# Attention projections of all segments made in the routing, two segments at a time, with fewer attention quarters there

**Profile.** The page is one execution under the profiler, slowest core; times in us unless marked ns, Lnnn a source line. Parts: engine busy times, 40 slices in busy tenths (PEclk is TensorE's granted clock), DMA queues, the critical chain, the costliest instruction groups (busy, mean ns, idle before and its releaser), DMA issues.

```text
span 357.5 us, 9569 instructions
## 1 busy us (share of the span) xinstructions
PE 299.7 (84%) x2712; PEld 219.0 (61%) x2712; DVE 239.1 (67%) x1092; ACT 242.0 (68%) x837; POOL 187.8 (53%) x253
## 2 busy tenths in 40 slices
PE   0578598766867778999999999999999999999850
PEld 0456486554655455767677777677777777676530
DVE  3587868899797863567576676767667576675620
ACT  2545768978778243777878776868687777778810
POOL 8500475765657750245444545464554767475670
PEclk9998768999899865999999999999999999999995
DMA  5999982222312224566666766555665899584302
GB/s 174 339 313 245 323 311 91 87 94 77 106 60 105 105 93 119 148 193 204 175 202 185 210 185 177 165 165 159 174 171 155 195 225 225 165 218 128 84 1 29
DMA packets 59136, 58.80 MB, mean 164 GB/s; under 512 B 9559, under 2 KB 54727, under 8 KB 59084
## 3 DMA queue, kind: packets, MB, share of 16 engines
q1 hardware_dynamic: 49260, 39.19, 39.2%
q0 software_dynamic: 9824, 19.00, 17.7%
HBM read 34.93 MB, written 27.41 MB: 174 GB/s over the span
## 4 chain that ended last, share of the span: by engine, by line
PE 57%; DVE 19%; ACT 10%; issue 8%; POOL 1%; SPq 1%; DMA 1%; DVEq 0%; POOLq 0%; ACTq 0%
PE Y L1001 9%; PE X L988 6%; PE X L978 5%; PE B L1069 5%; PE S L1046 5%; PE Y L1056 5%; DVE probs L652 5%; PE B L1021 4%; PE B L1081 4%; ACT probs L813 3%; PE B L1024 3%; ACT xn L765 3%; ACT qT L802 2%; PE Y L998 2%; DVE st L473 2%
## 5 line engine op out<-in xcount | busy, mean ns | idle before, releaser
L450 POOL DMA_INDIRECT out<-xin,sidx x96 | 95.1, 991 | 94.5 <-issue 94.5
L813 ACT ACTIVATE probs<-probs,nmax 128x128 f32<-128x128 f32 x256 | 99.8, 395 | 23.4 <-DVE nmax L652 23.4
L423 POOL DMA_INDIRECT rows<-xin,pos_i x64 | 61.8, 966 | 52.1 <-DMA rows<-pad 22.5
L652 DVE CUSTOM_DVE_ANT_0 probs<-S,causal 128x128 f32<-128x128 f32 x256 | 58.5, 283 | 21.7 <-PE S L1046 20.0
L788 ACT ACTIVATE xT<-X 128x512 f32<-128x512 f32 x48 | 28.7, 597 | 36.1 <-PE X L978 35.4
L813 ACT ACTIVATION_READ_ACCUMULATOR probs<-probs,nmax 128x1 f32 x256 | 49.6, 194 | 0.0
L1001 PE MATMUL Y<-w_now,hT 128*128 128x512 f32 x96 | 49.1, 592 | 0.0
L988 PEld LDWEIGHTS X<-xT,xin 128*64 128x64 f32 x384 | 20.0, 136 | 29.0 <-ACT xT L788 22.7
L619 DVE TENSOR_SCALAR xin<-xin 128x256 f32<-128x256 f32 x96 | 37.3, 429 | 0.0
L628 DVE SCALAR_TENSOR_TENSOR xin<-Y,xin 128x512 f32<-128x512 f32 x48 | 32.7, 681 | 5.3 <-PE Y L1001 5.0
L988 PE MATMUL X<-xT,xin 128*64 128x128 f32 x384 | 31.6, 285 | 0.0
(11 more groups left out here) (152 smaller groups left out, 575.6 us busy)
## 6 DMA issues: line engine op xcount, KB each, us to landing
xin<-rows SPq DMA_DIRECT2D x96, 129.5 KB
xin<-in_x SPq DMA_DIRECT2D x16, 512.0 KB, 9.2
xin<-in_w SPq DMA_DIRECT2D x96, 64.0 KB
w_now<-in_w SPq DMA_DIRECT2D x96, 64.0 KB
rows<-pad SPq DMA_DIRECT2D x2, 2072.0 KB, 19.9
out<-xin,sidx POOLq DMA_INDIRECT x96, 3.0
rows<-xin,pos_i POOLq DMA_INDIRECT x64
out<-att POOLq DMA_DIRECT2D x2, 512.0 KB
```

The source lines that it names most:

```text
L423: pool.indirect_dma_start(out=rows[:, :], out_offset=bass.IndirectOffsetOnAxis(ap=pos_i[:, n:n + 1], axis=0), in_=xin[:, k, r, :], in_offs ...
L450: pool.indirect_dma_start(out=out_rows[:, :], out_offset=bass.IndirectOffsetOnAxis(ap=sidx[:, s, t:t + 1], axis=0), in_=yb[:, s, t, :], in ...
L652: last = dve.tensor_tensor_reduce(probs[:, 4 * j + m, :], S[j][:, m * P:(m + 1) * P], causal[:, :], 1.0, HIGH, ALU.add, ALU.min, nmax[:, h ...
L813: last = act.activation(probs[:, 4 * j + m, :], probs[:, 4 * j + m, :], ACT.Exp, scale=-1.0, bias=nmax[:, h:h + 1], accum_out=psum[:, i % ...
```

**Timings so far.**

| what | value |
|---|---|
| time, median of 3 runs | 357.85 us (353.74 to 362.15) |
| time of the profiled execution | 359.33 us |
| its span in the trace | 357.5 us |
| busy PE (matmul) | 299.7 us, 84% |
| busy DVE / ACT / POOL | 239.1 / 242.0 / 187.8 us |
| chain that ended last | PE 57%, DVE 19%, ACT 10%, issue 8% |

**Reference program.**

```python
xn = layernorm(x)                                   # x: 4 x 2048 x 256
x + attention(xn) + ffn(xn)

def attention(xn):      # every 4th row of each stretch of 512: 16 segments of 128 rows
    xi = xn.reshape(b, s, 512, c)[:, :, 0::4, :]
    qkv = einsum('bsmc,ec->bsme', xi, w_in) + b_in  # 256 -> 3 x 256
    q, k, v = split(qkv, 3)                         # 16 heads of 16
    p = softmax(where(causal, q @ k.T / 4, -1e9))
    return zeros.at[every 4th row].set((p @ v) @ w_out.T + b_out)

def ffn(xn):            # 8192 rows, 32 experts
    e = argmax(xn @ router_w.T + router_b)
    return relu(relu(xn @ w1[e] + b1[e]) @ w2[e] + b2[e])
```

**Modification.**

- Queries, values and keys are made for two segments at a time, in the routing: queries and values in the even slots, keys in the odd ones, the last pair just behind slot 15. All pass through B, one after the other.
- They are kept: queries over the half of xTa whose transposed rows no longer are needed, keys over the other half, values in att (which later takes the attention's output). ScalarE copies queries and values out of PSUM, VectorE the keys. The block form of a segment's keys (kblk) and its padded values (v) are made from these copies, one segment ahead.
- Attention's quarters start in slot 11 in place of slot 1. Five of them stand in slots 11 to 15, one behind those, three in the gap, and 57 in the 48 pairs of the expert loop, so that nine pairs hold two. Two remain in the tail.
- The fourth parameter, WIDE, from which quarter on the probabilities are turned in a bank of their own, goes from 18 to 12, and three additions of finished segments move by one or two pairs.

```diff
-QUARTERS = {s: s - 2 for s in range(1, NSEG)}
-LAST_RANKS = 14
-GAP = [15, 16, 17]
-QUARTERS.update({NSEG + n: 18 + n for n in range(NPAIR)})
+FIRST = 11
+QUARTERS = {s: s - FIRST for s in range(FIRST, NSEG)}
+LAST_RANKS = NSEG - FIRST
+GAP = [LAST_RANKS + 1, LAST_RANKS + 2, LAST_RANKS + 3]
 TAIL = [66, 67]
-ADDED_AT = {30: (0, 4), 32: (4, 8), 34: (8, 11), 38: (11, 13), 42: (13, 14)}
-WIDE = 18
+LEFT = list(range(GAP[-1] + 1, TAIL[0]))
+LEFT_AT = {n: LEFT[n * len(LEFT) // NPAIR:(n + 1) * len(LEFT) // NPAIR] for n in range(NPAIR)}
+ADDED_AT = {30: (0, 4), 32: (4, 8), 35: (8, 11), 40: (11, 13), 44: (13, 14)}
+WIDE = 12
...
 # VectorE
+            def keys_out(m):
+                dve.wait_ge(k_psum, m + 1)
+                dve.tensor_copy(xTa[:, 2 * m:2 * m + 2, 0, :, :].rearrange("p i g n -> p g i n"),
+                                B[:, :].rearrange("p (g i n) -> p g i n", g=C, i=2)).then_inc(k_done, 1)
             def keys_values(i):
-                dve.wait_ge(kv_psum, i + 1)
+                dve.wait_ge(k_done, i // 2 + 1)
...
 # ScalarE
+            def queries_out(m):
+                act.wait_ge(q_psum, m + 1)
+                for g in range(C):
+                    last = act.activation(xTa[:, 2 * m:2 * m + 2, 1, g, :],
+                                          B[:, g * 2 * P:(g + 1) * 2 * P].rearrange("p (i n) -> p i n", i=2),
+                                          ACT.Identity, scale=-DH ** -0.5, bias=q_bias[:, g:g + 1])
                 last.then_inc(q_done, 1)
+            def values_out(m):
+                act.wait_ge(v_psum, m + 1)
+                act.activation(att[:, 2 * m:2 * m + 2, :].rearrange("p i d -> p (i d)"), B[:, :], ACT.Copy)\
+                    .then_inc(v_done, 1)
...
 # ScalarE, a slot
+                if s % 2 == 0 and s >= 2:
+                    queries_out(s // 2 - 1)
                 logits_out(s)
                 if s + 1 < NSEG:
                     normalise1(s + 1)
+                if s % 2 == 0 and s >= 2:
+                    values_out(s // 2 - 1)
...
 # TensorE
+            def projected(to, m, at):
                 for g in range(C):
                     for c in range(C):
+                        last = pe.matmul(to[:, g * 2 * P:(g + 1) * 2 * P].rearrange("p (i n) -> p i n", i=2),
+                                         w_in_s[:, c, at + g * P:at + (g + 1) * P], xTa[:, 2 * m:2 * m + 2, 0, c, :],
+                                         start=(c == 0), stop=(c == C - 1))
+                return last
+            def values(m):
+                pe.wait_ge(q_done, m + 1)
+                for i in range(2 * m, 2 * m + 2):
+                    for c in range(C):
+                        last = pe.matmul(B[:, (i - 2 * m) * D:(i - 2 * m + 1) * D], xTa[:, i, 0, c, :],
+                                         w_in_s[:, c, 2 * D:3 * D], start=(c == 0), stop=(c == C - 1))
+                last.then_inc(v_psum, 1)
...
 # TensorE, a slot: turn_x1(s), then
+                if s % 2 == 0 and s >= 2:
+                    queries(s // 2 - 1)
                 if s == 3:
                     biases()
+                if s % 2 == 1 and s >= 3:
+                    keys((s - 3) // 2)
                 if a is not None:
                     turn(a)
                     begin(a)
                 logits(s)
+                if s % 2 == 0 and s >= 2:
+                    values(s // 2 - 1)
                 if a is not None:
                     step_on(a)
...
 # TensorE, expert loop
             for n in range(NPAIR):
-                a = QUARTERS[NSEG + n]
+                a = LEFT_AT[n][0]
                 turn_x2(n)
                 turn(a)
...
                 step_on(a)
+                for a in LEFT_AT[n][1:]:
+                    quarter(a)
```

More of the change, by code:

```diff
@@ L145, in build @@
         hT = sb("hT", [P, P])
-        qT = sb("qT", [P, C, P])
         kblk = sb("kblk", [P, C, 2, P])
@@ L244, in build @@
         q_bias_done = sem("q_bias_done")
-        kv_psum = sem("kv_psum")
+        v_psum = sem("v_psum")
+        v_done = sem("v_done")
+        k_psum = sem("k_psum")
+        k_done = sem("k_done")
         kv_done = sem("kv_done")
@@ L635, in keys_values @@
                 for c in range(C):
-                    dve.scalar_tensor_tensor(kblk[:, c, :, :], B[:, c * P:(c + 1) * P][:, None, :].broadcast_to([P, 2, P]),
+                    dve.scalar_tensor_tensor(kblk[:, c, :, :], xTa[:, i, 0, c, :][:, None, :].broadcast_to([P, 2, P]),
                                              b_qk_s[:, C + c:C + c + 1], heads2[:, :, None].broadcast_to([P, 2, P]),
                                              ALU.add, ALU.mult)
+                dve.wait_ge(v_done, i // 2 + 1)
                 if i >= 2:
@@ L641, in keys_values @@
                 dve.tensor_copy(v[:, i % 2, :, :, 0:DH],
-                                B[:, D:2 * D].rearrange("p (h e d) -> p h e d", e=2, d=DH)).then_inc(kv_done, 1)
+                                att[:, i, :].rearrange("p (h e d) -> p h e d", e=2, d=DH)).then_inc(kv_done, 1)
             def maxima(i, j):
@@ L678, in drain @@
                 i, q = a // 4, a % 4
-                if q == 0 and i < NSEG:
-                    keys_values(i)
                 if q == 3 and i >= 1:
                     bias_out(i - 1)
+                if q == 3 and i + 1 < NSEG:
+                    keys_values(i + 1)
             def soften(a):
@@ L725, in _ @@
                     stats(s + 3)
+                if s % 2 == 1 and s >= 3:
+                    keys_out((s - 3) // 2)
+                if s == FIRST - 1:
+                    keys_values(0)
                 if soon_ranks(s) is not None:
@@ L730, in _ @@
             place(len(BATCHES) - 1)
+            keys_out(NSEG // 2 - 1)
             metadata(GAP[0])
@@ L735, in _ @@
             for n in range(NPAIR):
-                quarter(QUARTERS[NSEG + n])
+                quarter(LEFT_AT[n][0])
                 if n + 1 < NPAIR:
@@ L840, in turn @@
                     turn_probs((a - 2) // 4, (a - 2) % 4)
-            def begin(a):
-                if a % 4 == 0 and a // 4 < NSEG:
-                    queries(a // 4)
             def quarter(a):
@@ L848, in quarter @@
                 turn(a)
-                begin(a)
                 soften(a, 1)
@@ L874, in _ @@
                     normalise1(s + 1)
+                if s % 2 == 0 and s >= 2:
+                    values_out(s // 2 - 1)
                 if a is not None:
                     soften(a, 1)
+            queries_out(NSEG // 2 - 1)
             quarter(LAST_RANKS)
+            values_out(NSEG // 2 - 1)
             for a in GAP:
@@ L885, in _ @@
                 soften(a, 0)
-                begin(a)
                 hidden(n)
                 soften(a, 1)
+                for a in LEFT_AT[n][1:]:
+                    turn(a)
+                    soften(a, 0)
+                    soften(a, 1)
             for a in TAIL:
@@ L1006, in biases @@
                 pe.wait_ge(q_done, 1)
+                pe.wait_ge(v_done, 1)
                 for c in range(C):
@@ L1028, in queries @@
-            def queries(i):
-                pe.wait_ge(kv_done, i + 1)
[L1030 to L1037, removed]
+                        last = pe.matmul(to[:, g * 2 * P:(g + 1) * 2 * P].rearrange("p (i n) -> p i n", i=2),
+                                         w_in_s[:, c, at + g * P:at + (g + 1) * P], xTa[:, 2 * m:2 * m + 2, 0, c, :],
+                                         start=(c == 0), stop=(c == C - 1))
@@ new lines, in projected, with queries @@
+                return last
+            def queries(m):
+                pe.wait_ge(xTa_done, 2 * m + 2)
+                if m == 0:
+                    pe.wait_ge(w_attn_in, 32)
+                else:
+                    pe.wait_ge(k_done, m)
+                projected(B, m, 0).then_inc(q_psum, 1)
+            def values(m):
[5 more added lines that the diff above has]
+                last.then_inc(v_psum, 1)
@@ L1038, in scores, with keys @@
+            def keys(m):
+                pe.wait_ge(v_done, m + 1)
+                if m == 0:
+                    pe.wait_ge(bias_done, 1)
+                projected(B, m, D).then_inc(k_psum, 1)
+            def scores(i, js):
+                pe.wait_ge(q_done, i // 2 + 1)
+                pe.wait_ge(kv_done, i + 1)
                 if wide(i):
@@ L1045, in scores @@
                         group = slice(32 * j, 32 * j + 32)
-                        last = pe.matmul(S[j][:, c * D:(c + 1) * D], qT[group, c, :],
+                        last = pe.matmul(S[j][:, c * D:(c + 1) * D], xTa[group, i, 1, c, :],
                                          kblk[group, c, :, :].rearrange("p e n -> p (e n)"), start=True, stop=True)
@@ L1061, in attend @@
                 pe.wait_ge(rinv_done, i + 1)
-                if i + 1 < NSEG:
-                    pe.wait_ge(q_done, i + 2)
+                if i == 0:
+                    pe.wait_ge(k_done, NSEG // 2)
                 else:
@@ L1101, in step_on @@
```

(5 more changed lines are left out.)

**Estimate beforehand.** It took the expert loop as bound by TensorE and the routing by a chain with no engine full; 358 us, minus 10 in the loop, plus 1 in routing and gap, gave 349 us, range 338 to 360.

**Effect.** The kernel now needs 7.8% more time.

The changed kernel took 384.56 us (median of 4 runs, 383.1 to 387.91), the kernel before 356.1 us on the same chip: 1.078 times as long, 95% interval 1.072 to 1.085. The profiled execution took 387.91 us, its span is 386.2 us, 28.7 us more than before; it is the slowest of the four, whose spans go from 381.4 us.

What follows compares the result with a forecast made beforehand.

Steps and rivals of the forecast that it cites:

- nine second quarters in the loop: Expert loop: nine more quarters add 11 us of TensorE work, and pairs with two quarters give back 7 us, 0.8 each.
- the projections were to give the loop 28 us: Expert loop: query, key and value matmuls leaving it shorten it one for one, 2.6 us a segment, 28 us for 11.
- nine slots of the routing were to give back half a microsecond each: Routing, slots up to 10: with quarters out and projections in, each gains perhaps half a microsecond.
- the way to 366 us: Routing: projections between a slot's transposes and logits cost 1.3 us in each of 14 slots; slower by over 2% given 0.16.
- the forecast of about no change ahead of the loop: Routing and the gap before the expert loop: gains and losses sum to plus 1 us.
- what follows them was to lose about as much: Routing's end: slots 11 to 15 lose about one microsecond each, and the last projections lengthen the gap by 1 or 2.

**Why the prediction was wrong.**

The forecast was 349 us, from 10 us less in the expert loop and 1 us more ahead of it. Measured were 384.56 us. Three terms of the sum failed: nine second quarters in the loop were priced at 18 us and took about 36; the projections were to give the loop 28 us and gave about 17; and nine slots of the routing were to give back half a microsecond each and, freed of their quarters alone, gave nothing.

- **Main cause.** Nine attention quarters left slots 2 to 10 of the routing, where they had cost nothing on balance, for the expert loop, where each costs 3 to 4 us. The kernel before with the quarters moved alone, projections untouched, took 387.28 us against 357.8: the whole loss. Its slots 2 to 10, freed of nine quarters, took 59.40 us where they had taken 59.30, and its loop, from first pair to last, 226.6 us where it had taken 197.1. Pairs with one quarter took the same time in it as before; the growth is the second quarters, 3.4 us each, and the first two pairs. Moving the projections as well shortened the loop by 11.8 us, to 214.8, but hardly the kernel (384.56 us), whose profiled execution began its loop 8.1 us later. The projections moved without the quarters were not run.

- **The routing's slots.** The prediction gave each slot up to 10 half a microsecond back, since VectorE and ScalarE would have 1.5 and 2.3 us less to do in it. That step failed. A slot is a ring of single steps (normalise 1.58 us, transposes, copies, router's matmuls, some 6.3 us around), and the quarters ran in its gaps. With less to do, TensorE idled more, and its granted clock in these slots fell from 0.86 to 0.68, so that its own steps in the ring grew: 1.11 us for the router's matmuls, against 0.62, and 1.98 for the transposes, against 1.11. An estimate from these rows: with the clock kept up, a slot without a quarter would be up to 1.36 us shorter, so the quarters may well have cost the slots time that the clock they kept up gave back. No run kept the clock up in empty slots, so this part is argued. With the projections in the gaps the clock was 1.00 in one kernel with the same slots, and they took 59.0 us. The Trainium skill (TensorE: Matmul & The Clock Gate, Part 1) says that the throttled state is the default and that activity releases it; the trace agrees, with 0.68 at 38.47 us of TensorE work in 59.40 and 1.00 at 48.99 in 59.0.

- **A second quarter in a pair.** It was priced at 2.05 us: 1.25 of TensorE and an estimated 0.8 of hand-over, 18 us for nine. It took 4.0 us on the mean in the changed kernel, 32 us for the eight ahead of the last pair, and the last pair and the tail grew by 4.3. The term was sized by engine time, and a quarter without expert work beside it is a chain: scores, maxima, exponentials, transposes, copy, product, from engine to engine. With these quarters put behind the loop, where no expert work competes, they still took 3.5 us each (at a clock of 0.65 to 0.69), and the kernel 385.34 us, the same. Where within a pair the 4.0 us go is only partly settled. Five of the eight cost 3.1 us, at the full clock. Three cost 5.1 to 6.6: behind them TensorE stood about 2.8 to 3.1 us for probabilities, and its clock fell to the lower level (0.65 to 0.79 over the pair). Another order of ScalarE's work in the second quarter took one kind of pair from 7.04 to 6.04 us and another from 7.09 to 7.94.

- **The projections' share of the loop.** That their matmuls leave the loop one for one, because TensorE was busy 99% of it, was wrong by two fifths: 2.6 us a segment was forecast (28 us in all), and four pairs with one quarter fell from 16.88 to 15.36 us, 1.52. Only the pairs with a segment's first and fourth quarter held these matmuls, and without them something else limits those pairs. In the fourth quarters VectorE made the next segment's kblk and v (1.1 us) ahead of the maxima, and ScalarE's exponentials, its hT (the expert's hidden layer) and TensorE waited behind them. With that order turned, fourth quarters went from 3.77 to 3.26 us, the loop from 214.8 to 203.1 us, and the kernel to 369.31 us, still 1.022 times the time before (1.014 to 1.029). Of the 11.7 us in the loop 7 lie where the order acts; most of the rest is one pair that ran at a lower clock in the changed kernel.

- **Projections in a slot.** That they would lengthen the slot's chain by 1.3 us, the way to 366 us that the prediction named, is not what happened. In the profiled execution slots 2 to 10 took 4.8 us more, at a clock of 0.92, and the first pair began 6.7 us later. But three kernels with the same code there (the nine extra quarters behind the loop; kblk and v behind the maxima; another order on ScalarE in second quarters) began their first pair at 140.9, 141.2 and 142.1 us, against 141.1 before. In these three the forecast of about no change ahead of the loop was right in sum, and by luck: slots 2 to 10 were to gain 4.5 us and took between 0.3 less and 0.9 more, and what follows them was to lose about as much and took 0.1 to 1.3 less. Why the profiled execution, the slowest of its four, ran at the lower clock there stays open.

**What to carry to other kernels.**

Ask of each stage what sets its time before work is moved. In a stage bound by a chain, work of other engines in its gaps can cost nothing on balance, and taking it out can give nothing back; the same work costs its full chain where it stands without a partner. An engine that is busy 99% can stop being the limit as soon as it is relieved, and relief that falls on some iterations only is worth just the distance to those iterations' next limit, so cost each kind of iteration by itself. When an engine gets a new task, place it behind what others wait for.

**What the runs showed of the hardware.**

Removing a sixth of TensorE's busy time from a stage in which it was not full (46.33 to 38.47 us in nine slots of 59.3) lowered its granted clock from 0.86 to 0.68, and so TensorE's remaining steps on the chain became longer; the stage took the same time. The same slots with the projections in the gaps were granted 0.92, 0.97 and 1.00 in kernels that share this code, and took 64.1, 60.2 and 59.0 us. In the changed kernel's expert loop a wait of TensorE for 2.77 us was followed by matmuls at the lower level, 1.91 us in place of 1.02. With kblk and v behind the maxima, such a pair fell to 0.77 behind a wait of 1.78 us, and another stayed at 1.00 behind one of 2.07 us, so the length of the last wait alone does not tell it.
